# A fused layer stack on one core: two-column-set layers computed by seven half-size block products

### What does this kernel compute?

```python
x_not = jnp.take(field_vectors, not_idx, axis=1)                 # 512 x 2 x 1024
t = jnp.tanh(jax.nn.relu(x_not @ Wn1 + bn1) @ Wn2 + bn2)
iv = field_vectors.at[:, not_idx, :].set(t)

def pair_fuse(pairs, W1, b1, W2, b2):                            # W1: 2048 x 1024
    v = jnp.concatenate([jnp.take(iv, pairs[:, 0], axis=1), jnp.take(iv, pairs[:, 1], axis=1)], axis=-1)
    return jax.nn.relu(v @ W1 + b1) @ W2 + b2
and_out = pair_fuse(and_pairs, Wa1, ba1, Wa2, ba2)               # two pairs
or_out = pair_fuse(or_pairs, Wo1, bo1, Wo2, bo2)                 # one pair
...
sum_res = and_out.sum(axis=1) + or_out.sum(axis=1) + jnp.einsum('bfh,f->bh', iv, remaining)
return sum_res / count
```

### What does the change do?

Each of the three layers with two column sets is treated as a product of 2x2 blocks: the weight matrix in halves of outputs and inputs, the columns as two input halves by two sets. Seven block products (steps 0 to 6) take the place of eight. Steps 1 to 4 use sums and differences of weight blocks, made in place in the raw weight tile by DMAs of GpSimd that add to what is there; a sum is begun when VectorE has split the one before it. The matching sums of columns are made by VectorE. Even steps accumulate in one group of four banks, odd ones in the other; ScalarE copies the partial results of steps 0 to 2 out, and VectorE adds banks to them after steps 3 to 5. All loops are unrolled, and one operation now takes a pair of tiles (128x1024, columns and weights; 128x2048 in the copies and bank sums). One set of columns is loaded a second time and copied within the chip.

```diff
--- before.py
+++ after.py
...
+STEPS = 7
+PER_STEP = (2, 2, 4)
+FIRST = (0, 14, 28)
...
+        def load_weights(layer, step, p):
+            m, k = {0: (0, 0), 1: (1, 0), 4: (0, 0), 5: (0, 1), 6: (1, 1)}[step]
+            fill = FILLS[layer, step, p]
+            raw_free(fill)
+            row0, blk = block_rows(layer, k, p)
+            if layer == 1:
+                sp.dma_start(raws[fill.slot], plain_src(wn2, blk * P, half_cols(m))
+                             ).then_inc(w_landed[fill.slot], DMA)
+            else:
+                load_spread(sp, WEIGHTS[layer], row0, blk, half_cols(m), fill)
...
         slots = Slots(sp, not_idx)
-        load_not_part(sp, 0, 0, slots.n0)
+        load_half(sp, slots.n0, 0, not_land[0], not_landed[0])
+        load_weights(0, 0, 1)
...
-            spread_rows(sp, wn1, 2 * Q * pair, slice(0, HALF), pair % 2)
+        load_half(sp, field1, 0, not_land[2], not_landed[2])
+        load_weights(0, 1, 0)
+        load_half(sp, field1, 1, not_land[3], not_landed[3])
+        load_weights(0, 1, 1)
+        load_half(sp, slots.n0, 1, not_land[1], not_landed[1])
+        load_weights(0, 4, 0)
...
+        halves(0, 5)
+        load_weights(0, 4, 1)
+        load_weights(0, 5, 0)
+        halves(5, 6)
...
+        def add_block(layer, step, p):
+            m, k = {1: (1, 1), 2: (0, 0), 3: (0, 1), 4: (1, 0)}[step]
+            fill = FILLS[layer, 4 if step == 4 else 1, p]
+            if step in (1, 4):
+                pool.wait_ge(w_landed[fill.slot], fill.landed)
+            else:
...
+            if layer == 1:
+                pool.dma_start(raws[fill.slot], plain_src(wn2, blk * P, half_cols(m)),
+                               accum_op=ALU.add).then_inc(w_summed[fill.slot], DMA)
+            else:
+                for i in range(NQ):
+                    pool.dma_start(raws[fill.slot][i * Q:(i + 1) * Q],
+                                   spread_src(WEIGHTS[layer], row0, blk, half_cols(m), i),
+                                   accum_op=ALU.add).then_inc(w_summed[fill.slot], DMA)
+        add_block(0, 1, 0)
+        add_block(0, 1, 1)
         pool.wait_ge(bias_cleared, 1)
         for n, (b, spread) in enumerate(((bn1, False), (bn2, True), (ba1, False), (ba2, True),
...
+        for layer in range(3):
+            per = PER_STEP[layer]
+            if layer > 0:
+                for p in range(per):
+                    add_block(layer, 1, p)
+            add_block(layer, 4, 0)
+            for step in (2, 3):
+                for p in range(per):
+                    add_block(layer, step, p)
+            for p in range(1, per):
+                add_block(layer, 4, p)
...
+    def columns(layer, member, step, p):
+        if step in (1, 2, 6):
+            return chain(layer, p)
+        if step == 4:
+            return late(layer, p)
+        k, n = {0: (0, 0), 3: (1, 1), 5: (1, 0)}[step]
+        return in_block(layer, member, k, n, p)
...
+        def w_hi(n, fill, summed, is_spread):
+            if summed:
+                act.wait_ge(w_summed[fill.slot], summed)
+            else:
+                act.wait_ge(w_landed[fill.slot], fill.landed)
+            if n >= 2:
+                act.wait_ge(pairs_done, n - 1)
...
+        def keep(layer, step):
+            to = out_half(layer, *((0, 0), (1, 1), (0, 1))[step])
+            nc.scalar.copy(to, psum[(even(layer) + step) % 2]).then_inc(act_read, 1)
...
+        def output(layer, m, n, from_banks):
+            func = ACT.Tanh if layer == 1 else ACT.Relu
+            to = out_half(layer, m, n)
...
-                    bank = 2 * b + s
-                    blk = half * HB + b
-                    wait_bank(act, (BANKS - 1) * group, bank, BANKS, unit - 1)
...
+        for layer in range(3):
+            per = PER_STEP[layer]
+            for step in range(STEPS):
+                for p in range(per):
+                    n = pair_of(layer, step, p)
+                    fill_step = {2: 1, 3: 1}.get(step, step)
+                    w_hi(n, FILLS[layer, fill_step, p], SUMS.get((layer, step, p)), layer == 1)
+                    x_ready(layer, step, p)
+                    x_hi(n, columns(layer, member, step, p))
+                    if p == 1:
+                        if step in (1, 2, 3):
...
+        def w_lo(n, fill, is_spread):
+            dve.wait_ge(w_hi_ready, n + 1)
+            raw, hi, lo = raws[fill.slot], whi[:, ring(n), :].bitcast(F32), wlo[:, ring(n), :]
+            if is_spread:
...
+        def add_columns(layer, step, p):
+            b00, b01 = (in_block(layer, member, 0, n, p) for n in range(2))
+            b10, b11 = (in_block(layer, member, 1, n, p) for n in range(2))
+            to = late(layer, p) if step == 4 else chain(layer, p)
+            if step == 1:
...
+                ins = nc.vector.tensor_tensor(to, b00, b01, ALU.subtract)
+            elif step == 2:
...
+                ins = nc.vector.scalar_tensor_tensor(to, to, -1.0, b11, ALU.mult, ALU.subtract)
+            elif step == 4:
...
+                ins = nc.vector.tensor_tensor(to, b11, b01, ALU.subtract)
+            else:
...
+                ins = nc.vector.scalar_tensor_tensor(to, to, -1.0, b10, ALU.mult, ALU.subtract)
+            ins.then_inc(sums_ready, 1)
+        def join_banks(layer, step):
+            dve.wait_ge(pairs_done, pair_of(layer, step, PER_STEP[layer] - 1) + 1)
+            dve.wait_ge(act_read, ACT_READS_BEFORE[layer] + (3 if step == 3 else 2 if step == 4 else 1))
+            to = out_half(layer, *{3: (0, 1), 4: (1, 1), 5: (0, 0)}[step])
+            nc.vector.tensor_tensor(to, psum[(even(layer) + step) % 2], to, ALU.add
+                                    ).then_inc(dve_read, 1)
...
+        for layer in range(3):
+            per = PER_STEP[layer]
+            sums_after = {step * per + p - 1: (step, p) for step in (1, 2, 4, 6) for p in range(per)}
+            for step in range(STEPS):
+                for p in range(per):
+                    n = pair_of(layer, step, p)
+                    j = n - FIRST[layer]
+                    if p == 1 and step > 3:
+                        join_banks(layer, step - 1)
+                    w_lo(n, FILLS[layer, {2: 1, 3: 1}.get(step, step), p], layer == 1)
+                    x_lo(n, columns(layer, member, step, p))
+                    if layer == 0 and j < 3:
+                        for half in range(2):
+                            turn_negated((2, 3, 1)[j], half)
+                    if j in sums_after:
+                        add_columns(layer, *sums_after[j])
+                    if layer < 2:
+                        for _ in range((TURNS, TURNS_2)[layer].get(j, 0)):
...
+        def triple(n, u, b, banks, start, stop):
+            w_h, w_l, x_h, x_l = tiles(n, u)
+            product(banks, b, w_h, x_h, start, False)
+            product(banks, b, w_h, x_l, False, False)
+            return product(banks, b, w_l, x_h, False, stop)
+        def pair(n, banks, start, stop):
+            hi_waits(n)
+            lo_waits(n)
+            for u in range(2):
                 for b in range(HB):
-                    product(2 * b + s, whi[:, 0], b, xhi[:, s, :], True, False)
-                lo_waits(0, s + 1)
+                    last = triple(n, u, b, banks, start and u == 0, stop and u == 1)
+            last.then_inc(pairs_done, 1)
...
-        def quad_2(unit0, free, stop):
-            for j in range(4):
-                two_set_unit(unit0 + j, j, free if j == 0 else None, stop and j == 3)
...
+        def banks_free(layer, step):
+            reads = ACT_READS * layer
+            if step == 0 and layer > 0:
+                pe.wait_ge(dve_read, DVE_READS * layer)
+            elif step == 1 and layer > 0:
+                pe.wait_ge(c_ready, 4 * HB * layer)
+            elif step in (2, 3, 4):
+                pe.wait_ge(act_read, 3 * layer + step - 1)
+            elif step in (5, 6):
+                pe.wait_ge(dve_read, DVE_READS * layer + step - 4)
         pe.wait_ge(zeros_ready, 1)
...
+        for layer in range(3):
+            per = PER_STEP[layer]
+            for step in range(STEPS):
+                banks = psum[(even(layer) + step) % 2]
+                banks_free(layer, step)
+                for p in range(per):
+                    n = pair_of(layer, step, p)
+                    if n == 0:
+                        first_pair(banks)
+                    else:
+                        pair(n, banks, step in (0, 1, 5) and p == 0, p == per - 1)
...
```

More of the change, by code:

```diff
@@ L41, with pair_of, __init__, raw_fills @@
 JB = B // Q
-SPAN = H // NQ
 HALF = H // 2
 HB = BLK // 2
-LAND = SPAN // 2
 DMA = 16
[L47 to L53, removed]
-WARM_UP = 6
[L55 to L61, removed]
+QUADS = NQ * DMA
+WARM_UP = 6
+STEPS = 7
+PER_STEP = (2, 2, 4)
+FIRST = (0, 14, 28)
+OR0 = 56
+OUT0 = OR0 + 2 * BLK
+PAIRS = OUT0 + 2 * BLK
+X_OR0 = OR0
+X_OUT0 = X_OR0 + BLK
+ACT_READS = 7
+DVE_READS = 3
+HID = FIELDS * BLK
+SLOTS = 5
+def pair_of(layer, step, p):
```

(262 more changed lines are left out.)

560 lines of the change are left out of this document (262 added, 298 removed).

### Where does the old version spend its time?

How to read it: one execution, slowest core, us unless ns; L and a number is a source line. 1 busy time by engine, 2 the same in 40 slices (tenths; PEclk the granted TensorE clock), 3 DMA queues, 4 the chain that set the end, 5 groups by cost and what they waited for, 6 DMA issues and landing times.

```text
span 545.9 us, 8103 instructions
## 1 busy us (share of the span) xinstructions
PE 533.4 (98%) x2316; PEld 436.8 (80%) x2316; DVE 297.2 (54%) x482; ACT 207.9 (38%) x362; POOL 7.7 (1%) x22
## 2 busy tenths in 40 slices
PE   6899999999999999999999999999999999999995
PEld 2688888888888888888888888888888888888874
DVE  1756546555465475655656756545333425548454
ACT  1332633632633442323272323263333346443430
POOL 4001000000000000000000000000000000000000
PEclk9899999999999999999999999999999999999999
DMA  9937366586575121112112111124333322432443
GB/s 183 219 102 159 85 153 145 135 182 145 116 156 113 38 67 50 40 38 77 38 38 68 44 43 38 39 78 116 92 101 91 102 77 79 120 109 63 127 120 77
DMA packets 77274, 52.77 MB, mean 97 GB/s; under 512 B 9617, under 2 KB 69057, under 8 KB 77249
## 3 DMA queue, kind: packets, MB, share of 16 engines
q1 hardware_dynamic: 76672, 51.93, 39.1%
q10 hardware_dynamic: 320, 0.52, 0.3%
q0 software_dynamic: 256, 0.03, 0.1%
HBM read 50.36 MB, written 2.10 MB: 96 GB/s over the span
## 4 chain that ended last, share of the span: by engine, by line
PE 95%; DMA 1%; SPq 1%; DVE 1%; issue 0%; ACTq 0%; ACT 0%; DVEq 0%
PE acc L677 95%; DMA hidden_t<-in_r_field_vectors 1%; SPq L187 1%; SPq L78 0%; ACTq L801 0%; SPq L101 0%; DVE fields_t L650 0%; DVE fields_t L488 0%; DVE fields_t L653 0%; DVE x_lo L498 0%; ACT x_hi L353 0%; ACT w_hi L350 0%; ACTq L473 0%; DVEq L498 0%; ACTq L353 0%
## 5 line engine op out<-in xcount | busy, mean ns | idle before, releaser
L677 PE MATMUL acc<-x_hi,w_hi 128*128 128x512 f32 x768 | 299.0, 391 | 5.2 <-ACT x_hi L353 5.0
L677 PE MATMUL acc<-x_lo,w_hi 128*128 128x512 f32 x768 | 299.3, 390 | 0.0
L677 PE MATMUL acc<-x_hi,w_lo 128*128 128x512 f32 x768 | 258.2, 390 | 0.0
L677 PEld LDWEIGHTS acc<-x_hi,w_hi 128*128 128x128 f32 x768 | 144.5, 188 | 37.0 <-issue 6.8
L677 PEld LDWEIGHTS acc<-x_lo,w_hi 128*128 128x128 f32 x768 | 144.6, 188 | 30.1
L677 PEld LDWEIGHTS acc<-x_hi,w_lo 128*128 128x128 f32 x768 | 144.5, 188 | 30.0
L494 DVE TENSOR_TENSOR w_lo<-w_raw,w_hi 128x512 fp32r<-128x512 f32 x128 | 87.1, 680 | 110.3 <-ACT w_hi L350 110.2
L353 ACT CAST x_hi<-fields_t 128x512 fp32r (+1 forms) x112 | 64.9, 619 | 154.9 <-PE acc L677 145.7
L350 ACT CAST w_hi<-w_raw 128x512 fp32r<-128x512 f32 x128 | 79.3, 620 | 109.5 <-PE acc L677 78.1
L498 DVE TENSOR_TENSOR x_lo<-fields_t,x_hi 128x512 fp32r<-128x512 f32 x112 | 73.4, 688 | 66.0 <-ACT x_hi L353 65.5
L498 DVE TENSOR_TENSOR x_lo<-hidden_t,x_hi 128x512 fp32r<-128x512 f32 x64 | 42.7, 688 | 27.4 <-ACT x_hi L353 27.4
(11 more groups left out here) (28 smaller groups left out, 22.4 us busy)
## 6 DMA issues: line engine op xcount, KB each, us to landing
landing<-in_r_field_vectors SPq DMA_DIRECT2D x48, 256.0 KB, 4.4
w_raw<-in_L_rec_Wa SPq DMA_DIRECT2D x96, 128.0 KB, 2.6
w_raw<-in_L_rec_Wo SPq DMA_DIRECT2D x96, 128.0 KB, 2.5
w_raw<-in_L_rec_Wn SPq DMA_DIRECT2D x60, 128.0 KB, 2.9
hidden_t<-in_r_field_vectors SPq DMA_DIRECT2D x16, 256.0 KB, 7.5
out<-fields_t SPq DMA_DIRECT2D x4, 256.0 KB, 4.3
out<-fields_t SPq DMA_DIRECT2D x8, 128.0 KB, 2.5
w_raw<-in_L_rec_Wn ACTq DMA_DIRECT2D x4, 128.0 KB, 2.6
```

Of the source, the lines that this page charges most:

```text
L677: return nc.tensor.matmul(psum[bank], w[:, b * P:(b + 1) * P], x_tile, start=start, stop=stop)
```

### What were the times without the change?

| what | us | share of the span |
|---|---|---|
| median of 3 runs | 546.32 | |
| span of the profiled execution | 545.9 | |
| TensorE products busy | 533.4 | 98% |
| TensorE weight loads busy (beside the products) | 436.8 | 80% |
| VectorE busy | 297.2 | 54% |
| ScalarE busy | 207.9 | 38% |
| GpSimd busy | 7.7 | 1% |
| moved by DMA | 52.77 MB | 97 GB/s |

### What was expected?

TensorE was taken to bound the kernel almost everywhere. Removing 192 products (43.7 us) takes 546.3 to about 503 us; less 3 at the start, plus 12 for feeding, gives 512 us, range 499 to 534.

### What happened to the run time?

New time over old: 1.0129, so slower.

The changed kernel takes 554.87 us (median of 4 runs, 551.04 to 559.39), the kernel before 546.3 us. The ratio is 1.0129 with a 95% interval of 1.0092 to 1.0165: slower by a little over 1%, where 512 us was forecast. One of the four runs, in a slower state, is left out of the ratio, so what follows takes differences between kernels from ratios, each against the kernel before on the same chip, times 546.3 us. By the intervals, such a difference is uncertain by 2 to 2.5 us. The profiled execution has a span of 549.6 us.

The account below looks back on a forecast made before the run.

Parts of the forecast that it names:

- 192 products fewer are worth 43.7 us: Three layers with two column sets: 1344 products in place of 1536, at 0.2276 us each, take 546.3 to about 503 us.
- The first product needs half a field, which may give back 3 us at the start: Kernel start: one half field needed instead of two parts, perhaps some 3 us back; real products had waited until 17.88 us.
- 12 us for column work, transfers and late sums: Feeding side, mostly the first two layers: 12 us charged for VectorE's added work, more transfers and chained weight sums coming late.
- 38 MB into 172 us, 221 GB/s: First 172 us: some 38 MB of transfers, 221 GB/s, where the DMA engines were full at 216 to 218 GB/s.
- total of about 74 MB: Whole kernel: transfers were to grow from about 53 MB to about 74.
- VectorE about full in the first two layers: Splitting, column sums, a transpose and bank joins take about as much as a pair's 5.5 us; some microseconds lost.
- The strongest way to end slower: Adding transfers take about twice a plain one; 32 summed weight pairs each 2 us late (64 us), about 565 us.
- all ways to end slower together: Whole kernel: the chance given to the changed kernel ending slower, 0.10, against 0.89 for faster.

### Why was the prediction wrong?

**Main cause.** The change saved the products it was meant to save and gave all of it back: about 46 of the 50 us that TensorE lost lie in the two NOT layers, where weight sums (adding transfers into a raw weight tile) and field loads share DMA engines that are nearly or quite full (0.73 to 1.13 of their time from 12 to 200 us). With the sums left out the kernel took 528.3 us, 24.9 us less by ratio; with twelve field halves cut to one sixteenth of their bytes, 535.2 us, 18.5 us less; with both gone and a better order of issue, 516.6 us, 36.3 us less.

- *192 products fewer are worth 43.7 us.* Right. In the AND layer, where the fields had all landed, TensorE ran without a gap from 212 us on, at 0.227 us a product, though 64 adding transfers belong to that layer.
- *The first product needs half a field, which may give back 3 us at the start.* Wrong. It began at 13.04 us (before: 12.92), and the second pair at 22.62 us after a wait of 2.27 us.
- *12 us for column work, transfers and late sums, in a forecast of 512 us.* This is the step that failed. The loss was about 50 us, against 2.7 before. The forecast put 38 MB into 172 us, 221 GB/s, beside a rate of 216 to 218 GB/s, and took the small shortfall for a small cost. Its total of about 74 MB was low as well: 78.04 MB were moved. The kernel moved 36.7 MB from 12 to 200 us (GB/s times length, added over six windows), 195 GB/s on average, and the two layers lasted until 211.8 us. So a lack of rate is not the whole of it. Two things bear on it that the forecast named but did not price. An adding byte costs the engines more than a written one: the same 16.81 MB took 18.4% of their span added and 12.2% written, and with writes in place of adds the kernel took 546.8 us, 5.6 us less (GpSimd's shorter work on a write included). And the transfers do not only have to fit: a sum can start only when the one before it is split, and its 128 KB parts took 8.2 us to land in the first NOT layer, 5.4 in the AND layer.
- *Only waiting was priced, not what follows it.* The forecast charged only the time until an operand comes. Behind a gap of 4.01 us the next products started 0.43 us apart, and some 3 us later 0.23 us apart again. Such slow products made some 13 of the 50 us.
- *VectorE about full in the first two layers.* Right as a load, but not a main cause: with all of its work kept and the sums and most field bytes taken away, VectorE was busy for 0.87 to 0.97 of the time from 40 to 170 us, and the second NOT layer lost only 2.3 us.
- *The strongest way to end slower: adding transfers at twice a plain one, 32 pairs each 2 us late, 565 us.* The mechanism was close to the true one and had too little weight (all ways to end slower together had 0.10): an add cost 1.5 times a write, and the lateness fell on the sixteen summed pairs of the two NOT layers only, of 32 in all. Field halves that landed late had a share in it that the forecast did not name: one gap of 8.40 us stood behind such a half.

Was it the order of the queues and not the bytes? In part. With the same bytes, the small bias loads ahead of the sums and the sums in the order they are due, the kernel took 547.0 us, 6.6 us less; with VectorE's early transpose one pair later on top of that, 545.9 us, 8.0 us less. In the last of these the first NOT layer got back 10.9 us of its loss, and the second lost 5.6 more. Moving the transpose closed a gap of 7.95 us, but that layer gained only 1.9 us by it. The engines stayed at 201 to 224 GB/s, which fits a limit in the transfers: much of what one waiting place gave back the next one took. How the 24.9 us of the sums divide between their bytes and their chain (load, add, split, add again in one raw tile) was not tried and stays open. Nor was the end tried: a gap of 2.48 us ahead of 532.51, in front of the last pairs, and one of 0.82 us behind four bank reads of VectorE, are read from the trace alone; with the slow products behind them they come to 5.1 us.

The Trainium skill, DMA: Bandwidth & Descriptors, "Issuing engines are not separate DMA queues", says that transfers issued by different engines run on the same 16 DMA engines and interleave. The trace fits that: GpSimd's sums landed in 8.2 us beside field loads, in 5.4 later. The same page, "Rules for kernel authors", says that an accumulating transfer reads its destination and writes it later; the 18.4% against 12.2% fits that.

### What carries over to other kernels?

An algorithm that removes products but builds operands from more loads can move the limit to the transfers: work out bytes per microsecond for each stage, with added bytes at their dearer rate, and compare with the rate at which the engines were full. Here a demand at that rate was a loss and not a tie, because the transfers are chained and late ones left gaps with slow products behind them. Before reordering queues, look whether the engines are full: here, with full engines, a better order gave back 8.0 us of 50, and much of each closed gap opened again further on.

### What did the runs show of the hardware?

- An add in the DMA costs about 1.5 times a write in engine time (18.4% against 12.2% of the span for 16.81 MB, in 10304 packets against 6208). A 128 KB add in the AND layer landed in 5.4 us where a write took 3.2, by the median; GpSimd's longer work on an add (6.96 us for eight, 4.27 for eight writes) can be part of that.
- After gaps of 4.01, 8.40 and 6.53 us products started 0.43 us apart, the 1.2 GHz level, in place of 0.227 us at 2.4 GHz, and the granted clock of the stretch fell (0.74 from 40 to 60 us). Not every gap did this: directly behind one of 3.30 us, ahead of 182.06, they started 0.23 us apart. The Trainium skill, TensorE: Matmul & The Clock Gate, "Part 1: The HAM clock gate", names these two levels. The slow spacing here agrees with the 426.7 ns that it gives for 512 columns; the fast one is some 5% above its 215.7 ns, and the measurement decides.
